# Two banks for the projection and output products, another order of evictions, and the weight splits moved between slots

### Which function is being tuned?

```python
def _L0_xattn_ref(x, c, Wq, bq, Wk, bk, Wv, bv, Wo, bo):
    q = jnp.einsum('oc,bct->bot', Wq, x) + bq[None, :, None]
    k = jnp.einsum('oc,bct->bot', Wk, c) + bk[None, :, None]
    v = jnp.einsum('oc,bct->bot', Wv, c) + bv[None, :, None]
    ...                                   # 16 heads of 16 channels
    scores = jnp.einsum('bhkt,bhks->bhts', q, k) * SCALE
    p = jax.nn.softmax(scores, axis=-1)
    out = jnp.einsum('bhts,bhks->bhkt', p, v).reshape(B, H * K, T)
    return jnp.einsum('oc,bct->bot', Wo, out) + bo[None, :, None]

def _L0_ffn_ref(hidden_states, gate_w, w1, w2, w3):
    ...                                   # softmax of x @ gate_w.T, the two largest, cw = their shares
    for e in range(NUM_EXPERTS):
        h = jax.nn.silu(x @ w1[e].T) * (x @ w3[e].T)
        out = out + h @ w2[e].T * cw[:, e:e + 1]

x = x + jnp.tanh(g_xattn[0]) * _L0_xattn_ref(_layernorm(x, axis=-1), ctx_2048, ...)
x = x + jnp.tanh(g_ffn[0]) * _L0_ffn_ref(_layernorm(x, axis=-1), ...)
```

### What was edited?

The products of a slot, in the order of `ORDER`, go to the two PSUM banks MA and MC in turn, each with all six matmuls in one bank; before, all projections went to MA and all output products to MC. In a sub-step VectorE evicts the projection ahead of the normalization (`ON_AT`), and v3, t0, t1 and some steps stand in other sub-steps. TensorE does a sub-step's extra product between the two groups of score matmuls. ScalarE evicts k and q in slot 0. The splits of weights move: none in slot 0 (four before), quarters 0 to 7 in slot 1, four in each of slots 2 to 7, ten in slot 8 (eight before), four in slot 9 (two before). SyncE reads the inverse sums back ahead of the writes of k, and writes the low part of q ahead of the read of K.

```diff
-        EXTRA = {0: "k0", 1: "k1", 2: "q0", 3: "q1", 4: "v0", 5: "v1", 6: "v2", 8: "o0", 9: "o1",
-                 10: "v3", 13: "t0", 14: "t1", 15: "lg"}
-        ON_AT, LN_AT, XN_AT, XN2_AT, CS_AT, SPLIT_AT = 5, 7, 8, 11, 12, 3
+        ORDER = ("k0", "k1", "q0", "q1", "v0", "v1", "v2", "v3", "o0", "o1", "t0", "t1", "lg")
+        EXTRA = {0: "k0", 1: "k1", 2: "q0", 3: "q1", 4: "v0", 5: "v1", 6: "v2", 7: "v3", 8: "o0", 9: "o1",
+                 12: "t0", 13: "t1", 15: "lg"}
+        ON_AT, LN_AT, XN_AT, CS_AT, XN2_AT, SPLIT_AT = 5, 6, 8, 10, 11, 3
+        def bank(name):
+            return (MA, MC)[ORDER.index(name) % 2]
-        BUSY = {"k0": 4, "k1": 10, "q0": 4, "q1": 8, "v0": 3, "v1": 3, "v2": 3, "v3": 8}
+        BUSY = {"k1": 14, "q1": 6, "v0": 2, "v1": 2, "v2": 2, "v3": 6}
...
             if t.i is None and t.add == 0:
-                steps, first = (15, 15, 15, 15), At(None, 0, 0)
-            elif t.i is None and t.add == 1:
-                steps, first = (1, 3, 5, 7, 9, 11, 13, 14), At(None, 0, 4)
+                return []
+            first = At(t.i, 4 * t.mul, 4 * t.add)
+            if t.i is None and t.add == 1:
+                steps, first = (1, 3, 5, 7, 9, 11, 13, 14), At(None, 0, 0)
             elif t.i is None and t.add == B:
-                steps, first = (0, 2, 4, 6, 8, 10, 12, 13), At(None, 0, QUARTERS - 12)
+                steps = (0, 2, 4, 6, 7, 9, 10, 11, 12, 13)
             elif t.i is None and t.add == B + 1:
-                steps, first = (7, 7), At(None, 0, QUARTERS - 4)
+                steps, first = (2, 2, 10, 10), At(None, 0, QUARTERS - 6)
             else:
-                steps, first = (2, 6, 9, 12), At(t.i, 4 * t.mul, 4 * t.add + 4)
+                steps = (2, 7, 12, 14)
...
 SyncE, slot:
+                    if p and not b_:
+                        load_next()
...
-                    if a:
-                        wait(sp, g.qk, t, KQ_READS, 0, s_bog)
-                        wait(sp, g.kh, t, 1, 1)
-                        write(k_dram, ks, 0, (0, 1), g.kst)
                     if c:
                         wait(sp, g.zst, bc, 16, 16)
...
                     if a:
-                        wait(sp, g.kl, t, 1, 1)
+                        wait(sp, g.qk, t, KQ_READS, 0, s_bog)
+                        wait(sp, g.kh, t, 1, 1)
+                        write(k_dram, ks, 0, (0, 1), g.kst)
+                        wait(sp, g.kl, t, 1, 1, s_bog)
                         write(k_dram, ks, 1, (2,), g.kst)
...
 ScalarE, slot:
                     if not b_:
-                        if a and not guard:
-                            for n in range(WFS):
-                                load_quarter(At(None, 0, n))
+                        if a:
+                            if not guard:
+                                for n in range(2):
+                                    load_quarter(At(None, 0, n))
+                                act.wait_ge(s_wq, 16 * 3)
+                            for name in ("k0", "k1", "q0", "q1"):
+                                m = int(name[1])
+                                f, bias = (qf, bq_c) if name[0] == "q" else (kf, bk_c)
+                                act.wait_ge(g.a_full, A_USES[name] + 1)
+                                act.activation(f[:, m, :], bank(name)[:, :], ACT.Identity, scale=1.0 / WS,
+                                               bias=bias[:, m:m + 1]).then_inc(g.a_free, 1)
                         for _, q in splits:
                             load_behind(q)
                         return
+                    if not guard and t.i is None and t.add == 1:
+                        for n in range(2, WFS):
+                            load_quarter(At(None, 0, n))
...
 TensorE, project:
-                    wait(pe, g.a_free, t, NA, A_USES[what])
+                    n = A_USES[what]
+                    if n == 0:
+                        wait(pe, g.a_free, t, NA)
+                        wait(pe, g.c_free, t, NCU, 1 - 2 * NCU)
+                    elif n >= 2:
+                        wait(pe, g.a_free, t, NA, n - 1)
+                    into = bank(what)
...
 TensorE, slot:
                         if b_ and v + 1 < VS:
-                            scores(bb, 1 - par, v + 1)
+                            scores(bb, 1 - par, v + 1, (0,))
...
+                        if b_ and v + 1 < VS:
+                            scores(bb, 1 - par, v + 1, (1,))
```

More of the change, by code:

```diff
@@ L475, in read, with load_next @@
                                      dram.rearrange("(g s) r c n -> (s r c) g n", s=2)).then_inc(g.qk, 16)
+                    def load_next():
+                        nxt = t.before(-1)
+                        wait(sp, g.cc, nxt, 16, 0, s_bog)
+                        wait(sp, g.xc, nxt, 16, 0, s_bog)
+                        wait(sp, g.cl, nxt, 1)
+                        load_ctx(nxt)
+                        load_x(nxt)
+                    if p and not b_:
+                        load_next()
                     if c:
@@ L499, in slot @@
                     if a:
-                        wait(sp, g.kl, t, 1, 1)
+                        wait(sp, g.qk, t, KQ_READS, 0, s_bog)
+                        wait(sp, g.kh, t, 1, 1)
+                        write(k_dram, ks, 0, (0, 1), g.kst)
+                        wait(sp, g.kl, t, 1, 1, s_bog)
                         write(k_dram, ks, 1, (2,), g.kst)
[L502 to L509, removed]
+                    if p and b_:
+                        load_next()
                     if a:
@@ L513, in slot @@
                         write(q_dram, qs, 0, (0, 2), g.qst)
+                        wait(sp, g.ql, t, 1, 1, s_bog)
+                        write(q_dram, qs, 1, (1,), g.qst)
+                        weights(3, 5)
                         wait(sp, g.kst, t, KQ_WRITES, KQ_WRITES, s_bog)
@@ L519, in slot @@
                         read(K, k_dram)
-                        wait(sp, g.ql, t, 1, 1, s_bog)
-                        write(q_dram, qs, 1, (1,), g.qst)
                         wait(sp, g.qst, t, KQ_WRITES, KQ_WRITES, s_bog)
                         read(Q, q_dram)
-                        weights(3, 10)
+                        weights(5, 10)
                     else:
@@ L617, in slot @@
                         if not guard:
+                            pool.wait_ge(g.xl, 1)
                             constants()
@@ L925, in slot @@
                                 inverse_sums(bc, a or b_)
-                        what = EXTRA.get(v, "")
-                        name = what[0:2]
+                        name = EXTRA.get(v, "")
                         if c and a and v == 1:
                             inverse_sums(bc, a or b_)
[L930 to L942, removed]
                         if a and name in A_USES:
@@ L952, in slot @@
                                     wait(dve, g.ol, t, 1, -1)
-                                dve.tensor_scalar(f[:, m, :], MA[:, :], 1.0 / WS, bias[:, m:m + 1], ALU.mult, ALU.add)\
-                                    .then_inc(g.a_free, 1)
+                                if b_:
+                                    dve.tensor_scalar(f[:, m, :], bank(name)[:, :], 1.0 / WS, bias[:, m:m + 1],
+                                                      ALU.mult, ALU.add).then_inc(g.a_free, 1)
                                 if m == CT - 1:
@@ L968, in slot @@
                                     out=V[par][:, m, :, 0:DK],
-                                    in0=MA[:, (m % 2) * C:(m % 2 + 1) * C].rearrange("p (h c) -> p h c", h=H),
+                                    in0=bank(name)[:, 0:C].rearrange("p (h c) -> p h c", h=H),
                                     scalar=1.0 / WS, in1=bv_all[:, :].rearrange("p (h c) -> p h c", h=H),
                                     op0=ALU.mult, op1=ALU.add).then_inc(g.a_free, 1)
+                        if c and v == ON_AT:
+                            wait(dve, g.oz, bc, OZ, OZ + 16)
+                            wait(dve, g.ol, bc, 1, 1)
+                            if a:
+                                wait(dve, g.kl, t, 1, 1)
+                            dve.tensor_tensor(on[:, :, :], osum[par][:, 0:CT, :], zc[:, :, :], ALU.mult)\
+                                .then_inc(g.on, 1)
+                            wait(dve, g.on, bc, 1, 2)
+                            dve.tensor_copy(os_[:, 0], on[:, :, :]).then_inc(g.oh, 1)
+                            low(bc, os_, on, g.oh, g.ol)
                         if t.i is None and t.add == 0 and not guard and v == SPLIT_AT:
@@ L978, in slot @@
                             dve.wait_ge(s_bog, 2)
-                        if c and name in C_USES and what[2:] != "a":
+                        if c and name in C_USES:
                             wait(dve, g.c_full, bc, NCU, C_USES[name] + 1)
@@ L983, in slot @@
                                 wait(dve, g.xb, bc, CT, m + 1)
-                                dve.scalar_tensor_tensor(out=rest(bc, m), in0=MC[:, :], scalar=tgs_c,
```

(47 more changed lines are left out.)

### What does the profiler show before the change?

The page is one execution under the profiler, slowest core; times in us unless marked ns, Lnnn a source line. Parts: engine busy times, 40 slices in busy tenths (PEclk is TensorE's granted clock), DMA queues, the critical chain, the costliest instruction groups (busy, mean ns, idle before and its releaser), DMA issues.

```text
span 842.9 us, 14098 instructions
## 1 busy us (share of the span) xinstructions
PE 657.0 (78%) x4335; PEld 305.1 (36%) x4336; DVE 429.9 (51%) x769; ACT 317.6 (38%) x391; POOL 229.0 (27%) x176
## 2 busy tenths in 40 slices
PE   5728477987797787988898732328999999999993
PEld 4602112232321222323222120225666666666661
DVE  5656455846747567465563845394333333333330
ACT  0014455735565556555577600001222222222221
POOL 4012012411422224122220100143334544354422
PEclk8859869978889988796999865558999999999997
DMA  7576676737738577375576754754776787855433
GB/s 225 178 235 192 205 239 188 258 88 252 245 98 267 157 243 229 87 263 198 164 254 172 213 161 124 246 192 109 194 193 175 198 220 231 217 105 87 87 51 38
DMA packets 64435, 153.43 MB, mean 182 GB/s; under 512 B 8261, under 2 KB 13894, under 8 KB 62854
## 3 DMA queue, kind: packets, MB, share of 16 engines
q1 hardware_dynamic: 44848, 98.58, 35.6%
q0 software_dynamic: 9632, 22.55, 14.0%
q10 hardware_dynamic: 9910, 31.75, 13.0%
HBM read 92.04 MB, written 58.46 MB: 179 GB/s over the span
## 4 chain that ended last, share of the span: by engine, by line
PE 46%; DMA 20%; DVE 16%; issue 9%; POOL 3%; SPq 2%; PEldq 1%; ACT 1%; POOLq 0%; DVEq 0%; ACTq 0%
PE S L1434 15%; PE O L1455 8%; DMA weight_parts<-wp 6%; DMA ocz<-inverse_sums 6%; PE O L1296 6%; PE MA L1331 4%; DMA out<-yo,slot_out 3%; PE MC L1351 3%; PE S L1257 3%; DMA q_parts<-qs 3%; DVE wp L857 2%; PE MC L1331 2%; PE S L1421 2%; DVE wp L855 2%; POOL rstd L612 1%
## 5 line engine op out<-in xcount | busy, mean ns | idle before, releaser
L747 ACT ACTIVATE prob<-S 128x1024 f32<-128x1024 f32 x256 | 245.7, 1023 | 229.3 <-PE S L1257 158.4
L1296 PE MATMUL O<-prob,V 128*32 128x512 f32 x1024 | 155.0, 681 | 0.0
L1434 PE MATMUL S<-W,xT 128*128 x1032 | 149.0, 301 | 1.2 <-DVE xT L1197 1.2
L1257 PE MATMUL S<-Q,K 48*128 48x512 f16 x512 | 92.9, 422 | 51.6 <-ACT prob L747 43.7
L1434 PEld LDWEIGHTS S<-W,xT 128*128 128x128 f16 x1032 | 99.9, 98 | 38.5 <-issue 1.4
L676 POOL DMA_INDIRECT out<-yo,slot_out x43 | 68.9, 1603 | 121.6 <-ACT yo L797 71.4
L1455 PE MATMUL O<-W,hT 128*128 (+1 forms) x344 | 90.3, 381 | 1.0 <-DVE hT L1217 1.0
L1257 PEld LDWEIGHTS S<-Q,K 48*128 48x128 f16 x512 | 19.8, 95 | 180.4 <-ACT prob L747 150.8
L1205 DVE SCALAR_TENSOR_TENSOR hh<-S,act 128x320 f32<-128x320 f32 x43 | 21.1, 492 | 122.1 <-PE S L1434 122.1
L857 DVE SCALAR_TENSOR_TENSOR wp<-wf,wp 128x1024 f16<-128x1024 f32 x48 | 73.2, 1526 | 1.7
L610 POOL TENSOR_SCALAR veps<-mv 128x2 f32<-128x2 f32 x16 | 6.2, 385 | 197.7 <-DVE mv L997 101.6
(11 more groups left out here) (152 smaller groups left out, 706.2 us busy)
## 6 DMA issues: line engine op xcount, KB each, us to landing
wf<-wall ACTq DMA_DIRECT2D x48, 512.0 KB, 5.7
weight_parts<-wp SPq DMA_DIRECT2D x46, 512.0 KB, 6.9
W<-weight_parts SPq DMA_DIRECT2D x10, 2048.0 KB, 10.3
K<-k_parts SPq DMA_DIRECT2D x8, 1024.0 KB, 9.7
Q<-q_parts SPq DMA_DIRECT2D x8, 1024.0 KB, 7.4
k_parts<-ks SPq DMA_DIRECT2D x24, 256.0 KB
q_parts<-qs SPq DMA_DIRECT2D x24, 256.0 KB
ctx<-ctx_in SPq DMA_DIRECT2D x8, 512.0 KB, 10.4
```

Of the source, the lines that this page charges most:

```text
L747: act.activation(prob[:, u % RING, :], S[u % 2][:, :], ACT.Exp, scale=SCALE).then_inc(g.exp, 1)
L1257: last = pe.matmul(S[u % 2][:, s * T:(s + 1) * T], K[par][r0:r0 + rows_, 2 * g4 + n, st * P:(st + 1) * P], Q[par][r0:r0 + rows_, 2 * g4 + ...
L1296: last = pe.matmul(O[g4 % 2][2 * DK * j:2 * DK * (j + 1), :], V[par][:, st, head(g4, j), :], prob[:, u % RING, (j % 2) * T:(j % 2 + 1) * T ...
L1434: last = pe.matmul(ps, xT[par][:, xp * TT + k, :], W[:, bass.ds(off + (w * WCOL + (2 * k + n) * F), F)], start=(k == 0 and (xp, w) == (0, 0)),
```

### How long did it take before?

| | before |
|---|---|
| median of 3 runs (lowest to highest) | 844.95 us (843.52 to 846.76) |
| the profiled execution, its span | 844.76 us, 842.9 us |
| TensorE busy in the span | 657.0 us (78%) |
| VectorE busy | 429.9 us (51%) |
| ScalarE busy | 317.6 us (38%) |
| GpSimd busy | 229.0 us (27%) |
| the 256 exponentials of the scores on ScalarE | 245.7 us, 1023 ns each |
| the last score exponential starts at | 486.0 us |
| mean granted TensorE clock | 0.861 |

### What was predicted before the run?

The prediction took the attention stage to be bound by stalls of in-order engines, not one engine's work. From 845 us it took 13 for the start and 46 for six middle slots, added 10 for the tail: 796 us, range 776 to 820.

### What happened to the run time?

Change in run time: -8.2%.

The changed kernel takes 775.46 us (774.06 to 777.56, 4 runs) against 845.07 us of the kernel before in the same runs (843.52 to 846.76): a ratio of 0.9178, with a 95% interval of 0.9149 to 0.9207. The span of its profiled execution is 772.9 us, 70.0 less than before.

The account below looks back on a forecast made before the run.

Parts of the forecast that it names:

- The middle slots are bound by stalls: Six slots with all three batches: stalls of in-order engines, not one engine's work, set the time; 7.7 us each, 46 saved.
- two waits of TensorE, of 4.01 and 3.71 us: Each middle slot: third value product waits 4.01 us for evictions, second transpose 3.71 behind a weight split; 7.7 us nearly go.
- the clock: Middle slots: TensorE runs at a lower clock behind a stall; 1 us gained, given back for a new first-transpose wait.
- With two banks and the evictions first both waits should nearly go: Middle slots: alternating banks and evicting ahead of the normalization nearly remove both TensorE waits, 7.7 us a slot.
- I count 13 us saved for both slots together: Opening slot and slot 1: ScalarE's first exponential starts earlier, less what slot 1's eight splits and stores cost; 13 us saved.
- ScalarE's wait for the four splits: Opening slot: the first exponential waits for four weight quarters split by VectorE; moving them frees up to 12.7 us.
- the 45.9 us at which the scores stood: Start: first scores stand at 45.9 us while the first exponential runs at 58.6; the basis for the start's saving.
- The tail pays 10 us: Last two slots: more weight splits cost 8 us in the slot without projections and 2 in the last.
- The 2 us counted for the last slot: Last slot: four weight splits in place of two cost 2 us.
- The 6.3 us a split: Slot without projections: 50.67 us with eight splits means 6.3 us each if stores set its pace; ten splits counted as 8 more.
- The split of the score groups moves nothing: Sub-steps: an extra product between the two score groups leaves TensorE's work as it is; 0 us.

### Why the prediction fell short of the gain

The main cause of the gain is in the six middle slots, which give 53.6 of the 70.0 us, and it is an earlier DMA and other places in VectorE's program, not the banks: the kernel before with only the read of the inverse sums issued ahead of the writes of k, and the transposes, the conversion of the context and the weight splits in their new sub-steps, has middle slots of 269.6 us, against 325.2 before and 271.6 after the whole change. With the read alone they took 310.2 us; the places without the read were not run. The forecast of 796 us was 20.5 above the measured 775.46: 12.7 us of this lie at the start, 7.6 in the middle slots and under 1 behind them.

- **The middle slots are bound by stalls: right in kind, short in size.** Forecast were two waits of TensorE, of 4.01 and 3.71 us, as the loss of each slot, and 46 us for six slots; 53.6 came. TensorE's waits for VectorE in these slots fell from 44.8 to 11.0 us, by 33.8 and not by 46, since new ones stand ahead of the gate logits (8.6) and the first transpose (2.4). The term that was sized wrong is the clock, for which 1 us a slot was counted and given back: the granted clock was 0.83 to 0.92 in these slots before and 0.91 to 0.97 after, and the time of TensorE's matmuls fell from 273.7 to 256.4 us.
- **"With two banks and the evictions first both waits should nearly go": wrong in its cause.** Both waits did go, but not by these, so that 46 us came near the gain is luck. With all projections in one bank and all output products in the other, the rest of the change kept, the middle slots took 272.1 us, and with the normalization ahead of the evictions besides 272.7. What did it: with the read ahead the sums come back 3.5 us sooner (13.6 us after they were sent in slot 5, 17.1 before), so the eviction of the value product is hardly late and the wait for it falls from 25.4 to 6.8 us over the six slots; and the first transpose is evicted ahead of the split of its sub-step. The prediction read the 3.78 us that VectorE idled for that DMA and looked for the cure in the banks; the diff held another, two blocks of SyncE's program exchanged. The second bank is worth some 5.5 us in the whole kernel (781.0 us with one bank, 775.5 with two). The slot without projections took 56.8 us with one bank, where the second transpose waited 8.4 us for the eviction of the first, and 51.4 with two; but what follows it was 4.5 us shorter with one bank, so where the 5.5 us lie is not settled.
- **"I count 13 us saved for both slots together" at the start: the step that failed most.** 25.7 us came, 19.8 ahead of the first exponential and 5.9 in slot 1. ScalarE's wait for the four splits was real and sized about right: with the splits back in slot 0 the scores stood at 36.7 us and the first exponential ran at 48.5, 11.8 us later. But the prediction held the 45.9 us at which the scores stood for fixed, and they moved to 38.1. The traces show what moved. Before, VectorE evicted k behind the layer norm, so the second product of k, in the same bank, waited 7.15 us, and the norm itself took 2.74 us beside GpSimd's constants. After, the second product runs at 10.27 us in the other bank, ScalarE evicts k at 12.57, the norm takes 1.00, and the writes of q are issued at 19.46 us, 9.5 earlier. With the low part of q also written ahead of the read of K, the read of Q is issued at 32.44 us, 8.0 earlier, and the scores stand 5.5 us behind it before and 5.7 after. The timelines of slot 0, before and then after:

```profile
12.62 2.74 DVE L897 TENSOR_SCALAR xn<-residual,mv,rstd 128x512 f32<-128x512 f32 x2 [0.62 <-POOL rstd L612]
...
18.21 2.72 PE L1331 MATMUL MA<-cs,w4s 128*128 128x512 f16 x6 [7.15 <-DVE kf L953]
...
25.95 1.46 PE L1331 MATMUL MA<-xs,w4s 128*128 128x512 f16 x6
...
28.95 1.20 SPq L471 DMA_DIRECT2D q_parts<-qs  x2
...
40.40 0.36 SPq L474 DMA_DIRECT2D Q<-q_parts  x1
```

```profile
10.27 1.46 PE L1358 MATMUL MC<-cs,w4s 128*128 128x512 f16 x6
...
12.57 0.69 ACT L756 ACTIVATE kf<-MA,cols 128x512 f32<-128x512 f32 x1 [0.71 <-issue]
...
12.84 1.00 DVE L919 TENSOR_SCALAR xn<-residual,mv,rstd 128x512 f32<-128x512 f32 x2 [0.62 <-POOL rstd L622]
...
16.33 1.46 PE L1358 MATMUL MC<-xs,w4s 128*128 128x512 f16 x6
...
19.46 2.99 SPq L477 DMA_DIRECT2D q_parts<-qs  x3
...
32.44 0.36 SPq L480 DMA_DIRECT2D Q<-q_parts  x1
```

  Most of this does not need the second bank: in the two kernels with one bank and the rest of the change the scores stood at 41.8 and 38.6 us. How much each of ScalarE's evictions, GpSimd's later constants and SyncE's order brings was read from the traces and not tried alone. Slot 1's 5.9 us are open: it took 56.1 us with the splits as before, 56.6 with the score groups together and 57.0 with one bank, so most of them come from none of these.
- **The tail pays 10 us: right in sum.** Slot 8 grew by 9.7 us, and with eight splits back in it took 43.0 us in place of 51.4. The 2 us counted for the last slot did not show: its last logits ended 5.7 us sooner behind the last exponential, and the routing after them took 4.4 longer, so the sum is in part luck. The 6.3 us a split were read from a stretch of 50.67 us that reaches beyond the slot on both sides; cut at the exponentials it took 41.75, or 5.2 a split. The move of the splits as a whole brought nothing, or cost a little: with them as before, the changed kernel took 771.28 us (ratio 0.9143, interval 0.9127 to 0.9158, against 0.9178, 0.9149 to 0.9207).
- **The split of the score groups moves nothing: nearly.** With the groups together the changed kernel took 778.81 us, so the split gives about half a per cent, by intervals that just miss each other (0.9208 to 0.9252 and 0.9149 to 0.9207): it costs 0.1 us in each sub-step with a product, and gives more than that back at the end of the slots.
- **The range** of 776 to 820 us missed the measured 775.46 by 0.5 us at its lower end; the 12.7 us of the start alone would have brought the forecast to 783.

Two pages bear on this. The Trainium skill, in "Perfetto Trace Analysis", section "Matmuls", says that independent groups of matmuls should rotate through PSUM banks so that the eviction of one overlaps the next. In the middle slots no run here shows a gain in time from it (272.1 us with one bank, 271.6 with two): with one bank the second output product waited 9.9 us over the six slots for the eviction of the first, and with two the gate logits waited 8.6. In the slot without projections the runs agree with it: there two banks take away a wait of 8.4 us, and the slot is 5.4 us shorter. And the Trainium skill, in "DMA: Bandwidth & Descriptors", section "Queues, rings and completion order", says that the increment of a transfer's semaphore lands only after every earlier write of the same DMA engine. The traces fit this, though they do not tell it from a sharing of the engines: the read of the sums landed in 9.3 us behind two writes of k, and in 7.5 with those writes behind it.

### What carries over to other kernels?

When TensorE waits for an eviction, look at what the evicting engine itself waited for, and search the diff for what moves that: here a small read ahead of two writes in a DMA queue and other sub-steps for the transposes, a copy and the splits did all that a second bank was meant to do in the middle slots. A wait that is taken away alone may come back further on: the earlier read took 27 us out of one place and 12 of them returned at the next. And an instant read from a trace (here when the first scores stand) is no constant if the change touches what leads up to it.

### What did the runs show of the hardware?

VectorE's second half of a weight split takes 1.22 us alone and 3.04 us when GpSimd subtracts two tensors beside it (2.59 us). This is so in slot 5 of the changed kernel, and in the kernel before too, where the same instruction took 3.03 us. The Trainium skill, in "SBUF — State Buffer", section "Who interferes with whom", says that a VectorE instruction with two inputs in SBUF contends with a GpSimd instruction that reads SBUF, and calls the port pair that the two share an exclusive lock. The trace fits this: the split, which starts at 272.52 us, meets a GpSimd instruction that began at 271.89 and ends at 274.48, and it ends 1.08 us behind that, close to the 1.22 us that it takes alone.
